# Sending a convolution's two half-precision planes through DRAM one after the other, the high one first

## Chip, core and metric

The kernel runs on one core of a Trainium2 chip. The metric is the device time of one execution in microseconds (us): the median over the runs of a kernel.

## What is computed

Sixteen images x (128 channels, 28 x 28 = 784 positions) go through a block of convolution, a block of thresholded attention and a mixture of eight experts, each added to its input:

```python
x = x + conv(group_norm(x))        # depthwise 3x3, scale and ReLU, drop channels under 4.0, 1x1, ReLU
t = tokens(x)                      # 784 tokens of 128 channels per image
t = t + attn(layer_norm(t))        # q, k, v thresholded to 0/1; causal (q.k > 0.1) @ v
t = t + moe(layer_norm(t))         # top 2 of 8 experts, 128 -> 512 -> 128, gelu
x = images(t)
```

The thresholds need nearly the accuracy of float32. The normalised image that the depthwise convolution reads is therefore held as two float16 planes, a high one (the value rounded) and a low one (what the rounding left).

## The kernel before, in words

**Steps.** The first part of the program (up to some 440 us) is a software pipeline of 19 steps, one image entering per step. Step k normalises image k ("norm"), runs the convolution of image k-1 ("cnv"), projects the tokens of image k-2 ("add"), runs the attention of image k-3 ("att") and routes image k-4 to its experts ("moe"). Steps 0 to 9 and 14 to 18 are written out; steps 10 to 13 are a loop of two turns with two steps each, in which image numbers are registers. Steps 1 to 8 also prepare the weights of one expert each. Then comes the expert stage: 105 tiles of 256 rows, and a last part that sums the two experts' rows of each token. Its first tiles need the tables that VectorE makes in step 17, right after the placing of image 13.

**Order.** Everything is written out by hand: each engine has one function `body(step)` that lists its work of a step in order, and an engine waits on semaphores. An instruction thus waits for its semaphores and for all that stands ahead of it on its own engine.

**The planes.** In step k ScalarE's `normalise` (line 866) writes xn64, `high_plane` (line 872, f16) writes the high plane into an SBUF buffer with a border of zeros (`plane`, in the profile conv_y), and GpSimd (line 525) subtracts and writes the low plane. SP, the queue that issues most DMAs, then sends both planes to DRAM (`conv_planes`, line 358, 450 KB) and reads them back as four "parts" (line 361, 225 KB each): part s holds the high plane (s = 0 and 2) or the low plane (s = 1 and 3), 32 partitions by 4 groups of channels, so that TensorE's convolution (line 607, 72 matmuls) can treat 32 channels with all of their terms at once. That is `stack_planes`; the convolution of the next step waits for all four parts.

**GpSimd** has two kinds of work in a step: the low plane (line 525) and, from step 4 on, 14 indirect DMAs (line 541, "sends") that scatter the routed image's rows to DRAM. The low plane of a step stands ahead of that step's sends and behind those of the step before.

**SP in a step**: a bias row of the weights being prepared (line 369, steps 1 to 8); in step 8 a wait until all sixteen splits of weights are done (`w_lo_ready`, VectorE's line 1270); then the finished attention block t2 of image k-3 to its place in `t2_all` (line 376, 392 KB) and a second copy of image k-1 into x1 (line 379), which VectorE's block sum of the same step (line 1184) reads; then `stack_planes`; then image k+2 into xb (line 387). The wait for the weights is there since the staged float32 weights lie in the upper part of `t2_all`, in the columns from 4352 on, which the copies of images 5 to 15 overwrite.

**ScalarE in a step**: signs of the attention's scores (line 910), square roots (933), the token normalisation (891), `normalise` (866), the copy of the turned tokens (900), the convolution's ReLU (879), the routed image's normalisation (891 again), `high_plane` (872), the high half of the routed rows (921), the high half of weights (927, 928), the second ReLU (886), two thresholds (915). **VectorE** adds the attention to its input (line 1203), splits the routed rows (1259) and weights (1270) and makes the block sum (1184). On **TensorE** a step begins, for this text, with the first matmul of line 607; behind it stand attention (691), projections (661, 640), the 1x1 convolution (619), and the next step's scores (681), of which the one for the last block of keys comes after the first 16 matmuls of line 607.

## Time and profile before

| | us |
|---|---|
| median of three runs | 821.54 |
| lowest and highest run | 815.57, 826.0 |
| the profiled execution | 828.75 |
| its span, first to last instruction | 826.8 |
| busy: TensorE | 655.6 (79%) |
| busy: VectorE | 582.1 (70%) |
| busy: ScalarE | 493.5 (60%) |
| busy: GpSimd | 477.5 (58%) |

The profile is of one execution, 2 us longer than its span. In its rows PE is TensorE, PEld TensorE's weight load, DVE VectorE, ACT ScalarE, POOL GpSimd, and SPq the queue SP; L607 is line 607 of the kernel above. Buffers appear under the name of the memory that they share: conv_y holds the planes and the stacked parts, xb_x the inputs and x1, p_area many small buffers (xt, t2 and the rows to send among them), t_all is `t2_all`. An idle time counts only where the engine is on the path that ends last. PEclk is the clock granted to TensorE, 1.00 being 2.4 GHz and 0.50 being 1.2 GHz.

### The profile page before, as it was taken

How to read it: one execution, taken by the hardware profiler on the slowest of the kernel's cores; microseconds unless marked ns; L12 is line 12 of the kernel's file. 1: busy time of each engine (PE TensorE's matmuls, PEld its weight loads, DVE VectorE, ACT ScalarE, POOL GpSimd, SP SyncE). 2: the span in 40 equal slices, each digit the busy share in tenths (PEclk: the TensorE clock that was granted, in tenths of full speed). 3: DMA queues.
4: the chain of work that ended last, by engine and by line, in shares of the span. 5: the costliest groups of instructions: out<-in, count | busy, mean ns of one | idle time of the engine just before them, and what ended most of it. 6: DMA issues, size and time to landing. Idle time of an engine off the chain costs nothing.

```text
span 826.8 us, 20777 instructions
## 1 busy us (share of the span) xinstructions
PE 655.6 (79%) x6748; PEld 511.3 (62%) x6748; DVE 582.1 (70%) x1772; ACT 493.5 (60%) x954; POOL 477.5 (58%) x488
## 2 busy tenths in 40 slices
PE   0167888888677879878787998999799999999533
PEld 0034554555444455545454887989699999999422
DVE  3356799987766878977774777795566666666757
ACT  1115578765554657766564878877577777777000
POOL 4000026666436555666666467777777777777730
PEclk9978999996887788987977999999899999999655
DMA  7933434554344554544514334455455445457997
GB/s 212 211 97 88 121 97 140 158 152 124 96 112 128 152 160 130 150 133 125 143 60 96 73 79 90 91 95 108 108 109 103 95 94 103 90 93 190 274 323 259
DMA packets 137041, 108.71 MB, mean 131 GB/s; under 512 B 98195, under 2 KB 119191, under 8 KB 136946
## 3 DMA queue, kind: packets, MB, share of 16 engines
q1 hardware_dynamic: 120034, 75.00, 37.4%
q0 software_dynamic: 13888, 26.03, 11.6%
q10 hardware_dynamic: 3024, 6.43, 2.3%
q8 instruction: 58, 0.95, 0.5%
q14 instruction: 37, 0.30, 0.2%
HBM read 45.26 MB, written 42.85 MB: 107 GB/s over the span
## 4 chain that ended last, share of the span: by engine, by line
PE 34%; DVE 16%; DMA 16%; ACT 10%; POOL 10%; issue 7%; SPq 5%; DVEq 0%; POOLq 0%; ACTq 0%
PE pair_d L805 12%; DMA conv_y<-conv_planes 5%; POOL expert_rows L551 5%; PE pair_c L788 5%; PE pair_a L607 5%; PE pair_b L788 5%; DMA out<-seen_g 4%; ACT p_area L891 4%; DMA conv_planes<-conv_y 4%; POOL dispatched_rows L541 3%; DVE xb_x L1433 2%; DVE st L1135 2%; PE pair_c L691 2%; DMA expert_rows<-conv_y,dest 2%; SPq L361 1%
## 5 line engine op out<-in xcount | busy, mean ns | idle before, releaser
L541 POOL DMA_INDIRECT dispatched_rows<-p_area,pos x224 | 216.9, 968 | 106.8 <-issue 69.1
L551 POOL DMA_INDIRECT expert_rows<-conv_y,dest x210 | 224.7, 1070 | 77.5 <-issue 60.0
L805 PE MATMUL pair_d<-w,xb_x 128*128 x2520 | 170.4, 221 | 0.0
L992 ACT ACTIVATE xb_x<-seen_g 128x512 f16<-128x512 f32 x210 | 121.0, 625 | 59.4 <-PE pair_d L805 58.4
L805 PEld LDWEIGHTS pair_d<-w,xb_x 128*128 128x128 f16 x2520 | 154.1, 99 | 2.6
L1433 DVE TENSOR_TENSOR xb_x<-seen_g,xb_x 128x512 f16<-128x512 f32 x210 | 135.7, 688 | 19.3 <-ACT xb_x L992 19.2
L607 PE MATMUL pair_a<-conv_y,p_area 128*32 128x392 f16 x1152 | 75.8, 414 | 37.4 <-DMA conv_y<-conv_planes 34.2
L525 POOL TENSOR_TENSOR conv_y<-conv_y 128x784 f16<-128x784 f32 x16 | 26.0, 1626 | 131.1 <-ACT conv_y L872 131.1
L1449 DVE TENSOR_TENSOR conv_y<-pair_d,share 128x256 f32<-128x256 f32 x105 | 44.4, 423 | 67.1 <-PE pair_d L805 66.6
L788 PE MATMUL pair_b<-xrt,w 128*128 128x256 f16 x636 | 79.4, 275 | 0.7 <-DMA xrt<-dispatched_rows 0.7
L788 PE MATMUL pair_c<-xrt,w 128*128 128x256 f16 x624 | 78.8, 278 | 0.0
L607 PEld LDWEIGHTS pair_a<-conv_y,p_area 128*32 128x32 f16 x1152 | 32.9, 114 | 65.3 <-issue 50.4
L788 PEld LDWEIGHTS pair_b<-xrt,w 128*128 x636 | 60.5, 99 | 7.6 <-issue 1.0
L788 PEld LDWEIGHTS pair_c<-xrt,w 128*128 x624 | 60.2, 100 | 7.1
L802 PE MATMUL pair_d<-b,two_rows 128*128 x210 | 46.5, 222 | 18.0 <-DVE xb_x L1433 17.8
L910 ACT ACTIVATE seen_g<-pair_a 112x784 bf16<-112x784 f32 (+2 forms) x48 | 30.6, 637 | 49.5 <-PE pair_a L681 49.4
L985 ACT ACTIVATE seen_g<-pair_b 128x512 f32<-128x512 f32 x106 | 56.8, 587 | 2.4 <-PE pair_b L788 1.6
L910 ACT ACTIVATE seen_g<-pair_c 112x672 bf16<-112x672 f32 (+1 forms) x64 | 30.1, 471 | 47.1 <-PE pair_c L681 47.0
L985 ACT ACTIVATE seen_g<-pair_c 128x512 f32<-128x512 f32 x104 | 55.8, 586 | 0.7 <-PE pair_c L788 0.6
L891 ACT ACTIVATE p_area<-pair_b,shift,rstd 112x128 f32<-112x128 f32 x112 | 40.8, 468 | 4.6 <-DVE shift L1164 4.0
L681 PE MATMUL pair_c<-p_area 128*112 128x512 bf16 (+4 forms) x80 | 27.0, 373 | 19.2 <-DVE gs L1128 16.1
L1203 DVE TENSOR_TENSOR p_area<-pair_c,xb_x 128x784 f32<-128x784 f32 x16 | 24.9, 1555 | 17.6 <-PE pair_c L691 17.2
(235 smaller groups left out, 1149.9 us busy)
## 6 DMA issues: line engine op xcount, KB each, us to landing
conv_y<-conv_planes SPq DMA_DIRECT2D x64, 225.0 KB, 4.5
xb_x<-in_x SPq DMA_DIRECT2D x32, 392.0 KB, 4.3
p_area<-expert_rows SPq DMA_DIRECT2D x12, 784.0 KB, 18.0
conv_planes<-conv_y SPq DMA_DIRECT2D x16, 450.0 KB, 3.0
t_all<-p_area SPq DMA_DIRECT2D x16, 392.0 KB, 3.0
out<-seen_g ACTq DMA_DIRECT2D x16, 392.0 KB, 10.4
t_all<-in_L_ffn_W SPq DMA_DIRECT2D x16, 256.0 KB, 6.2
dispatched_rows<-p_area,pos POOLq DMA_INDIRECT x224
```

The source lines that it names most:

```text
L541: pool.indirect_dma_start(xs, bass.IndirectOffsetOnAxis(ap=pos[:, u, t, k:k + 1].bitcast(U32), axis=0), rows[:, u, t, :].bitcast(U32), Non ...
L551: pool.indirect_dma_start(ys, bass.IndirectOffsetOnAxis(ap=dest[:, place, slot, s:s + 1].bitcast(U32), axis=0), y[:, t % STORE_DEEP, s, :] ...
L607: last = T.matmul(pa[g * GROUP_CHANNELS:(g + 1) * GROUP_CHANNELS, h * BANK:h * BANK + HALF], tap_w[:, g, tap, :], stacked_rows[:, u, g, ky ...
L788: last = T.matmul(hp[:, f * TILE:(f + 1) * TILE], w1[:, wp, bass.ds(w0 + f * P, P)], xrt[:, slot, xp, :], start=(m == 0), stop=(m == 2))
L802: T.matmul(dst, two_rows[:], b2[:, bass.ds(c0, P)], start=True, stop=False)
L805: last = T.matmul(dst, ghl[:, t % 2, gp, f * TILE + s * P:f * TILE + (s + 1) * P], w2[:, wp, bass.ds(w0 + f * P, P)], start=False, stop=(f ...
L891: last = A.activation(out_[:, t, 0:width], pair[0:TT, t * P:t * P + width], ACT.Identity, scale=rstd[0:TT, n0 + t:n0 + t + 1], bias=shift[ ...
L910: A.activation(seen[:, t * L + t * TT:(t + 1) * L], score_pair(t)[0:TT, 0:L - t * TT], ACT.Sign).then_inc(S["seen_ready"], 1)
L985: A.activation(half_of(g, t, h), hp[:, h * BANK:(h + 1) * BANK], ACT.Gelu, scale=1.0 / WSCALE).then_inc(S["g_ready"], 1)
L992: A.activation(ghl[:, t % 2, 0, h * 2 * TILE:(h + 1) * 2 * TILE], half_of(g, t, h), ACT.Copy).then_inc(S["g_hi_ready"], 1)
L1433: V.tensor_tensor(ghl[:, t % 2, 1, h * 2 * TILE:(h + 1) * 2 * TILE], gv(t, h), ghl[:, t % 2, 0, h * 2 * TILE:(h + 1) * 2 * TILE], ALU.subt ...
L1449: V.tensor_tensor(y[:, t % STORE_DEEP, :, :], pd[:, b0:b0 + 2 * P].rearrange("p (s c) -> p s c", s=2), bc_last(share[:, half, slot, :], P) ...
```

## The change

Four edits. (1) `stack_planes` is split: `stack_high` sends the high plane alone to DRAM, as soon as it is written; `stack_low` waits for that transfer, reads the parts 0 and 2 back, then waits for the low plane, sends it and reads the parts 1 and 3. Each transfer to DRAM is now 225 KB, and there is a new semaphore, `high_out`. (2) On SP `stack_high` stands ahead of the copy of t2 and the reload of x1, and `stack_low` behind them. (3) On ScalarE `high_plane` moves up to right behind `normalise`. (4) The wait for the staged weights moves from the weight step 8 to the copies that overwrite them: image 5 (step 8) waits for the first expert's two splits, image 6 (step 9) for all sixteen.

```diff
@@ -83,6 +83,8 @@
 LOGITS = NT * P
 NORMS = 2 * NT + 1
 STEPS = IMAGES + 3
+OVER_FIRST = (IMAGES * L - 2 * E * HID) // L
+assert (OVER_FIRST + 1) * L <= IMAGES * L - 2 * E * HID + HID and OVER_FIRST + 4 < 10
 LOOP_FROM, LOOP_TO = 10, IMAGES - 2
 SUM_PARTS = 7
 DVE_STEPS = {"x": 4, "norm": 7, "z": 16}
@@ -227,7 +229,7 @@
         S = {n: sem(n) for n in (
             "w_loaded", "pool_const", "w_turned", "w_copied", "consts_ready", "bn_var", "bn_root",
             "dve_taps", "taps_ready", "dve_set", "b2_split", "b2_moved",
...
             "h1_ready", "pwm_ready", "pw_ready", "h2_ready", "x1_ready",
             "stats1_ready", "stats2_ready", "var_ready", "root_ready", "norm_ready",
             "t1_ready", "xn1_ready", "xnt_ready", "xt_ready",
@@ -347,19 +349,30 @@
                 sp.wait_ge(S[name], value)
                 sp.sem_inc(S["plane_gate"], 1)
 
-            def stack_planes(i, j, u):
+            def stack_high(i, j, u):
 
                 if some(64 * j):
                     gate(f"stacked_{u}", 64 * j)
                 if some(i - 1):
                     gate("conv_ready", i - 1)
                 gate("xhi_ready", i + 1)
+                sp.dma_start(planes[u, 0], plane[:, 0, :]).then_inc(S["high_out"], 16)
+
+            def stack_low(i, u):
+
+                gate("high_out", 16 * i + 16)
+                for s in (0, 2):
+                    stack_part(s, u)
                 gate("xlo_ready", i + 1)
-                sp.dma_start(planes[u].rearrange("n c x -> c n x"), plane[:, :, :]).then_inc(S["plane_out"], 16)
+                sp.dma_start(planes[u, 1], plane[:, 1, :]).then_inc(S["plane_out"], 16)
                 gate("plane_out", 16 * i + 16)
-                for s in range(PARTS):
-                    sp.dma_start(stacked[s * GROUP_CHANNELS:(s + 1) * GROUP_CHANNELS, u, :, :],
-                                 planes[u, s % 2].rearrange("(g p) x -> p g x", p=GROUP_CHANNELS)).then_inc(S[f"stacked_{u}"], 16)
+                for s in (1, 3):
+                    stack_part(s, u)
+
+            def stack_part(s, u):
+
+                sp.dma_start(stacked[s * GROUP_CHANNELS:(s + 1) * GROUP_CHANNELS, u, :, :],
+                             planes[u, s % 2].rearrange("(g p) x -> p g x", p=GROUP_CHANNELS)).then_inc(S[f"stacked_{u}"], 16)
 
             def body(step):
                 j = step.j
@@ -367,19 +380,23 @@
                     n = step.k - WEIGHTS_FROM
                     sp.wait_ge(S["w_mean"], n + 1)
                     sp.dma_start(staged[P - 1:P, 0, n, :], a["L1_ffn_b1"][n:n + 1]).then_inc(S["b1_loaded"], 16)
-                    if n == E - 1:
-                        sp.wait_ge(S["w_lo_ready"], 2 * E)
+                if step.image(0):
+                    stack_high(*step.image(0))
                 if step.image(3):
 
                     i, _, u = step.image(3)
                     sp.wait_ge(S["t2_ready"], i + 1)
+                    if isinstance(i, int) and i == OVER_FIRST:
+                        sp.wait_ge(S["w_lo_ready"], 2)
+                    if isinstance(i, int) and i == OVER_FIRST + 1:
+                        sp.wait_ge(S["w_lo_ready"], 2 * E)
                     sp.dma_start(t2_all[:, bass.ds(i * L, L)], t2[:, u, :]).then_inc(S[f"t2_kept_{u}"], 16)
 
                     if not isinstance(i, int) or i + 2 < IMAGES:
                         sp.dma_start(x1[:, u, :], x_img[bass.ds(i + 2, 1)].rearrange("a c l -> c (a l)")).then_inc(S[f"again_{u}"], 16)
                 if step.image(0):
-                    i, j, u = step.image(0)
-                    stack_planes(i, j, u)
+                    i, _, u = step.image(0)
+                    stack_low(i, u)
                 if step.image(0) and (not isinstance(step.k, int) or step.k + 2 < IMAGES):
 
                     i, _, u = step.image(0)
@@ -948,6 +965,7 @@
                     norm_rows(xn, pb, 0, range(NT), "xn1_ready")
                 if norm:
                     normalise(norm[0], norm[2])
+                    high_plane(norm[0])
                 if add:
                     copy_xt(add[0])
                 if cnv:
@@ -956,9 +974,6 @@
                     if some(moe[0]):
                         act.wait_ge(S["lo_ready"], moe[0])
                     norm_rows(xf, pd, NT, range(NT), "xn2_ready", P - 1)
-                if norm:
-                    high_plane(norm[0])
-                if moe:
                     high_rows(*moe)
                 if with_weights(step):
                     high_weights(step.k - WEIGHTS_FROM)
```

SP's rows of step 8 before; conv_planes<-conv_y sends the planes, conv_y<-conv_planes reads a part, t_all<-p_area is t2, the first xb_x<-in_x is x1's reload and the last one the next image:

```order
L369 DMA t_all<-in_L_ffn_b 1x512 [waits w_mean]
L376 DMA t_all<-p_area 128x784 [waits t2_ready,w_lo_ready]
L379 DMA xb_x<-in_x 128x784
L358 DMA conv_planes<-conv_y 128x2x900 [waits stacked_0,conv_ready,xhi_ready,xlo_ready]
L361 DMA conv_y<-conv_planes 32x4x900 [waits plane_out]
L361 DMA conv_y<-conv_planes 32x4x900 x3
L387 DMA xb_x<-in_x 128x784 [waits xn_ready]
```

and the rows of the same step now:

```order
L382 DMA t_all<-in_L_ffn_b 1x512 [waits w_mean]
L359 DMA conv_planes<-conv_y 128x900 [waits stacked_0,conv_ready,xhi_ready]
L393 DMA t_all<-p_area 128x784 [waits w_lo_ready,t2_ready]
L396 DMA xb_x<-in_x 128x784
L374 DMA conv_y<-conv_planes 32x4x900 [waits high_out]
L374 DMA conv_y<-conv_planes 32x4x900
L367 DMA conv_planes<-conv_y 128x900 [waits xlo_ready]
L374 DMA conv_y<-conv_planes 32x4x900 [waits plane_out]
L374 DMA conv_y<-conv_planes 32x4x900
L404 DMA xb_x<-in_x 128x784 [waits xn_ready]
```

The high plane's transfer now stands ahead of the wait for t2 and the weights, two parts behind x1's reload, and the low plane's transfer and the other two parts behind these. Step 9 has the same order, with the full wait at t2.

ScalarE's rows of step 9 before, from the token normalisation to the routed rows' high half; line 872 is the high plane:

```order
L891 ACTIVATE p_area<-pair_b,shift,rstd 112x128 [waits xnt_ready,norm_ready]
L891 ACTIVATE p_area<-pair_b,shift,rstd 112x128 x6
L866 ACTIVATE conv_y<-xb_x,shift,gs 128x784 [waits xlo_ready]
L900 ACTIVATE p_area<-pair_b 128x784 [waits xnt_ready,v_ready]
L879 ACTIVATE conv_y<-pair_a,bn 128x784 [waits conv_ready,pw_ready]
L891 ACTIVATE p_area<-pair_d,shift,rstd 112x127 [waits lo_ready]
L891 ACTIVATE p_area<-pair_d,shift,rstd 112x127 x6
L872 ACTIVATE conv_y<-conv_y 128x28x28 [waits xn_ready,plane_out]
L921 ACTIVATE p_area<-p_area 112x7x128 [waits xn2_ready,sent_1]
```

and now, where line 889 is the high plane:

```order
L908 ACTIVATE p_area<-pair_b,shift,rstd 112x128 [waits xnt_ready,norm_ready]
L908 ACTIVATE p_area<-pair_b,shift,rstd 112x128 x6
L883 ACTIVATE conv_y<-xb_x,shift,gs 128x784 [waits xlo_ready]
L889 ACTIVATE conv_y<-conv_y 128x28x28 [waits xn_ready,plane_out]
L917 ACTIVATE p_area<-pair_b 128x784 [waits xnt_ready,v_ready]
L896 ACTIVATE conv_y<-pair_a,bn 128x784 [waits conv_ready,pw_ready]
L908 ACTIVATE p_area<-pair_d,shift,rstd 112x127 [waits lo_ready]
L908 ACTIVATE p_area<-pair_d,shift,rstd 112x127 x6
L938 ACTIVATE p_area<-p_area 112x7x128 [waits xn2_ready,sent_1]
```

The high plane has moved ahead of the copy of the turned tokens, the ReLU and the routed image's normalisation. The orders on TensorE, VectorE and GpSimd are as before.

## Rows read from the trace of the kernel before

**Rows 1.** Chain that ended last, steps 11 and 12: start us, us, what.

```profile
296.60 1.63 POOL conv_y L525
...
298.31 3.02 DMA conv_planes<-conv_y
...
301.41 0.34 SPq L361
...
302.76 5.61 DMA conv_y<-conv_planes
```

**Rows 2.** Timeline, TensorE: start, us, line; in brackets the idle before and its releaser.

```profile
42.07 0.52 PE L607 MATMUL pair_a<-conv_y,p_area 128*32 128x392 f16 x4 [10.97 <-DMA conv_y<-conv_planes]
...
61.62 0.52 PE L607 MATMUL pair_a<-conv_y,p_area 128*32 128x392 f16 x4 [1.52 <-DMA conv_y<-conv_planes]
...
201.21 0.52 PE L607 MATMUL pair_a<-conv_y,p_area 128*32 128x392 f16 x4 [0.64 <-ACT seen_g L910]
...
233.88 0.52 PE L607 MATMUL pair_a<-conv_y,p_area 128*32 128x392 f16 x4 [5.64 <-DMA conv_y<-conv_planes]
...
308.51 0.85 PE L607 MATMUL pair_a<-conv_y,p_area 128*32 128x392 f16 x8 [2.30 <-DMA conv_y<-conv_planes]
...
332.30 0.87 PE L607 MATMUL pair_a<-conv_y,p_area 128*32 128x392 f16 x16 [1.12 <-DMA conv_y<-conv_planes]
...
401.74 1.23 PE L607 MATMUL pair_a<-conv_y,p_area 128*32 128x392 f16 x16 [3.37 <-DMA conv_y<-conv_planes]
```

**Rows 3.** Groups of waits, TensorE and SP: total us, times, longest.

```profile
PE pair_a L607 <- DMA conv_y<-conv_planes: 34.2, 10, 11.0
...
SPq L376 <- DVE w L1270: 8.8, 1, 8.8
```

**Rows 4.** Timeline, VectorE, step 8: the block sum.

```profile
222.64 1.03 DVE L1184 SCALAR_TENSOR_TENSOR xb_x<-conv_y,gs,xb_x 128x784 f32<-128x784 f32 x1 [4.24 <-DMA xb_x<-in_x]
```

**Rows 5.** Timeline, step 13 (first send: step 12): ScalarE, TensorE, GpSimd.

```profile
337.38 0.83 ACT L900 ACTIVATE p_area<-pair_b 128x784 f32<-128x784 f32 x1 [0.35 <-PE pair_b L635]
...
341.49 0.89 ACT L872 ACTIVATE conv_y<-conv_y 128x784 f16<-128x784 f32 x1
...
351.14 0.30 PE L681 MATMUL pair_c<-p_area 128*112 128x224 bf16 x1
...
325.31 0.94 POOL L541 DMA_INDIRECT dispatched_rows<-p_area,pos  x1 [2.71 <-DVE p_area L1259]
...
342.62 1.64 POOL L525 TENSOR_TENSOR conv_y<-conv_y 128x784 f16<-128x784 f32 x1
...
346.96 0.94 POOL L541 DMA_INDIRECT dispatched_rows<-p_area,pos  x1 [2.70 <-DVE p_area L1259]
```

**Rows 6.** Instructions of lines 358, 376 and 361, in that order: DMA to landing.

```profile
DMA to landing us min/median/max: 2.8/3.0/7.9
...
DMA to landing us min/median/max: 2.7/3.0/4.7
...
DMA to landing us min/median/max: 3.1/4.5/6.6
```

**Rows 7.** Stretches (us, busy times, PEclk, DMA share, GB/s): conv starts of steps 4, 7, 11, 13.

```profile
105.50:127.50 22.00, 18.40 (x166) 11.74 (x166) 21.05 (x77) 16.56 (x32) 7.22 (x6) 1.00 0.43 128
...
175.00:201.20 26.20, 22.58 (x166) 15.31 (x167) 21.49 (x80) 16.65 (x33) 16.84 (x17) 0.79 0.47 136
...
283.80:308.50 24.70, 20.54 (x164) 12.75 (x165) 19.62 (x79) 15.63 (x30) 15.02 (x17) 0.78 0.50 143
...
332.30:354.40 22.10, 16.95 (x168) 11.38 (x172) 20.17 (x82) 15.67 (x30) 13.42 (x15) 1.00 0.55 155
```

**Rows 8.** Timeline, SP: the first image's parts.

```profile
35.47 1.77 SPq L361 DMA_DIRECT2D conv_y<-conv_planes  x4
```

**Rows 9.** Stretches of step 10: DMA share and GB/s at the end.

```profile
270.00:272.00 2.00, 1.96 (x9) 0.92 (x7) 1.93 (x4) 2.00 (x6) 0.00 (x0) 1.00 0.86 263
...
272.00:274.00 2.00, 2.00 (x7) 1.10 (x6) 1.93 (x4) 1.85 (x3) 1.61 (x1) 1.00 0.01 2
```

More of the change, by code:

```diff
@@ L229, in build @@
             "dve_taps", "taps_ready", "dve_set", "b2_split", "b2_moved",
-            "x_loaded_0", "x_loaded_1", "again_0", "again_1", "gstat_ready", "gmean_ready", "gvar_ready", "xn_ready", "xhi_ready", "xlo_ready", "plane_out", "stacked_0", "stacked_1", "tile_gate", "plane_gate", "conv_ready",
+            "x_loaded_0", "x_loaded_1", "again_0", "again_1", "gstat_ready", "gmean_ready", "gvar_ready", "xn_ready", "xhi_ready", "xlo_ready", "high_out", "plane_out", "stacked_0", "stacked_1", "tile_gate", "plane_gate", "conv_ready",
             "h1_ready", "pwm_ready", "pw_ready", "h2_ready", "x1_ready",
```

## Prediction

> **What bounds the kernel now.** Of the profile I read the share of each engine first: TensorE is the busiest, but its stalls are not spread evenly, so no share decides. The chain that ended last runs, between 200 and 405 us, again and again through the same pieces: GpSimd's low plane, the transfer to conv_planes, the four transfers to conv_y, the convolution [rows 1]. The tail that ends in step 12 takes 10.3 us: the low plane ends at 298.2, the transfer of both halves takes 298.31 to 301.33, the four parts are issued from 301.41 on, 0.45 apart, and the convolution starts at 308.51 [rows 1, 2].
>
> The groups of waits give it a price: TensorE waited ten times, 34.2 us, for the stacked planes [rows 3]. I then looked at each convolution's start [rows 2]. The first two waits (10.97 and 1.52) belong to the start-up; the other eight, 21.7 us, lie in steps 9 to 16 (233.88, the first, 5.64; 401.74, the last, 3.37). In step 8 there is none: there the gap is 0.64 and ends with ScalarE. From 201.21 to 401.74 I call the start of step k's convolution C(k).
>
> Step 8 shows a second stall. The queue SP waited 8.8 us for line 1270, VectorE's split of staged weights [rows 3], so t2 and x1's reload went out late, and VectorE's block sum waited 4.24 us for that reload [rows 4].
>
> **The change, part by part.**
>
> *The finer wait.* In step 8 the copy of image 5 needs only expert 0's split, long done, so t2 and x1 go out as in other steps and the 4.24 us vanish. SP is also free for the planes then, so C(9)'s wait of 5.64 falls to the 0.64 of step 8. Both lie on the path, one behind the other: -4.2 - 5.0 = **-9.2 us**. The full wait is now in step 9, some 20 us after the last split: nothing.
>
> *High plane earlier on ScalarE.* Line 872 takes 0.89 [rows 5] and now stands ahead of the copy of line 900, where ScalarE idles 0.35 in step 13 at full clock. The copy is 0.54 later, and I charge the step 0.5 at full clock (none of it is sure to be hidden). Where the clock is low, TensorE hands over later and ScalarE idles longer there: nothing. In steps 3 to 8 ScalarE's row of work is the same in sum; I take +1.0 us for these six (ends 0 and 6 x 0.89 = 5.3; nearer to 0, as what stands at the end of the step, line 915, is no later).
>
> *How early the low plane can be.* Not as early as the high one. GpSimd works in order, and ahead of a step's low plane stand the 14 sends of the step before. In step 13 they run from 325.31 on, 17.3 us, and line 525 starts at 342.62, when they end [rows 5]: moving the high plane (it ended at 342.38) would have brought nothing there. So this queue is what is late next.
>
> *The tail behind the low plane.* The last transfer shrinks from 450 to 225 KB. Landing takes at least 2.8 us for 450 KB and 2.7 for 392 KB [rows 6]; bytes hardly matter, and the same slope gives 2.4: I take 2.5 (ends 1.5, half, and 3.0). Then two parts instead of four: the second is issued 0.45 after the first and lands in 3.1 to 5.6 [rows 1, 6]; I take 4.0. With 0.35 between these pieces and up to the convolution the tail is 7.3 us (5.4 to 9.4) instead of 10.3.
>
> *Period by GpSimd's queue.* The first send of step 13 is at 346.96, C + 14.7 [rows 2, 5]; with 0.5 for the later copy 15.2. From C(k): 15.2 to the first send, 17.3 sends, 1.64 low plane, 7.3 tail, and that is C(k+2). Period (15.2 + 17.3 + 1.64 + 7.3) / 2 = 20.7 us at full clock. In step 12 the first send is at C + 16.8 (325.31 less 308.51): 21.5.
>
> *Period by the compute chain.* In step 13, at full clock (1.00) [rows 7], the last score before the next convolution ends at 351.44 [rows 5]; with the gap of 0.64 the convolution could start at 352.08, 19.8 us after 332.30, 20.3 with the 0.5. In step 11 (granted 0.78, 24.7 us long) [rows 7] the wait is 2.30, which shows at 308.51 [rows 2], so 24.7 - 2.3 + 0.64 = 23.0. That is 2.7 us for 0.22 of the clock, 12.3 for a whole unit.
>
> *Which clock.* Step 11, with its wait, has 0.78; of the steps with none two show 1.00 (105.5 to 127.5) and 0.79 (175.0 to 201.2) [rows 7]. Their middle, 0.90, is my value: compute 21.5, GpSimd no more, so 21.5 us a step. By the Trainium skill (TensorE: Matmul & The Clock Gate, HAM oscillation) it is waits for DMA between bursts that throw the clock back; step 13, at 1.00 and without a long gap until its end, agrees, and by the rule alone the period would be 20.7.
>
> C(9) to C(16) is 167.86 us now [rows 2] and 7 x 21.5 = 150.5 after: **-17.4 us** (-23 at 20.7; -7 at 23.0).
>
> *Start-up.* Here the split costs. The first planes land 7.9 us after issue, behind the weights [rows 6], and the first part was issued at 35.47 [rows 8]. Now only the high half lands then, SP issues parts 0 and 2, then the low half at 36.5, which lands at 39 to 41 behind these parts; parts 1 and 3 then need 4.6, so the first convolution starts at 43.7 to 45.8, not 42.07: **+2.5 us**. The second one's wait, 1.52 against 0.64 [rows 2], goes, since image 1's planes no longer wait for image 0's convolution: **-0.9**.
>
> *DMA traffic.* The early parts, 450 KB, now go out beside t2 and the reload, 784 KB. At 270 to 272 us, on t2 and the reload, the engines moved 263 GB/s, and at 272 to 274 they stood idle (share 0.01) [rows 9]; such idle time takes the parts. Cover gone: see rival 2.
>
> **Sum.** -9.2 + 1.0 - 17.4 + 2.5 - 0.9 = -24.0. The expert stage starts from the tables that VectorE makes right behind step 17's placing; nothing in it is changed, and it shifts as a whole. The profiled execution took 828.75 us, so 804.75. It lies 0.9% above the median shown (821.54); the same 24.0 from that median gives 797.5, my forecast. Measurement tells about 2% from no change, that is 805.1.
>
> **Rivals.**
> 1. *Better than forecast: full clock and a short tail.* Tail 5.4 gives GpSimd's queue (15.2 + 17.3 + 1.64 + 5.4) / 2 = 19.8, and compute's 20.3 decides: 7 x (23.98 - 20.3) = 25.8 instead of 17.4, so 789. For it: step 13. Against: the clock of 0.79 in a step without that wait.
> 2. *The low plane queues behind the early parts.* t2, reload and two parts are 1.23 MB in one queue, issued from about C + 6 on (a microsecond after the copy of line 900, which stands at C + 5.1 [rows 5]). At 263 GB/s they take 4.7 us, at half that 9.4, and are gone at C + 11 to 15; the low plane is issued at C + 15.2 + 17.3 + 1.64 - 21.5 = 12.6. Up to 2.8 us late, half of it per step, on top of 21.5 and of lower clock for longer waits: a period of 22.5 to 23.5, 3 to 10 us gained in place of 17.4, so 805 to 812. The Trainium skill (DMA: Bandwidth & Descriptors, Queues, rings and completion order) says that a queue's descriptors are taken in order and that a semaphore's increment lands only after earlier writes of that DMA engine. For it: transfers up to 7.9 us [rows 6]; against: the idle 2 us at 272 [rows 9].
> 3. *Only the finer wait pays.* If GpSimd's queue and the tail leave the period at 24, the sum is -9.2 + 2.6 = -6.6: 815. For it: line 525 already waits for sends in step 13. Against: a shorter tail is worth half its 3 us per step whatever comes before.
> 4. *Slower than before: the clock.* If waits stay short but many and TensorE runs at its lower level (1.2 of 2.4 GHz) for most of steps 9 to 15, the compute chain decides: 20.3 + 12.3 x (1 - clock). It is slower than before once the period is over 24.9, at a mean clock under 0.63. At 0.6 it is 25.2: 7 x 1.2 - 6.6 = +1.8, so 823. For it: the four steps of rows 7, between 0.78 and 1.00, show how much hangs on it. Against: the lowest is 0.78, with the waits in.
>
> **How the numbers follow.** Forecast 0.62 (790 to 805), rival 1 0.10, rival 2 0.18, rival 3 0.06, rival 4 0.04, half of that over 2%. Faster by over 2%: 0.72; within: 0.26; slower: 0.02. The start-up, -0.9 to +5 with its ends, and the six steps of 0 to 5.3 lie within these bands. Range 787 to 812: it takes in rival 1 but for its best, and rival 2; what is outside is rivals 3 and 4 and a tail of rival 1.
>
> **What would show it.** Right: the wait for conv_planes in steps 9 to 16 under 1 us each; in step 8 no wait of the block sum; GpSimd's line 525 starting right at the end of the sends and no longer idle for ScalarE; C(9) to C(16) near 150; the first convolution some 2.5 us later. Wrong: line 525 still waiting for ScalarE, low-plane transfers over 4 us, first sends later than C + 17, or a clock under 0.8 in steps without waits.

## The result and the profile after

The changed kernel took 787.5 us (median of ten runs, 780.87 to 793.25), the kernel before 820.65 beside it (ten runs, 815.57 to 828.4): a ratio of 0.9583, interval 0.9544 to 0.9623, faster by 33 us. Forecast were 24.0 and 797.5 us; 787.5 lies at the very end of the range given. The profiled execution took 789.02 us, its span 787.1. Ratios leave out executions that took over 1.5% more than the fastest of their kernel, and the profiles of e7, e8 and e13 below are of such executions.

Behind the change line 607 (the convolution) is line 624, 872 (high plane) 889, 525 (low plane) 542, 541 (sends) 558, 361 (parts) 374, 376 (t2) 393, 1184 (block sum) 1199, 589 (weight mean) 606, 915 (thresholds) 932, 619 (1x1 convolution) 636, 661 and 640 (projections) 678 and 657, 900 (copy of the turned tokens) 917, 891 (normalisations) 908; line 359 sends the high plane, 367 the low one. Starts of convolutions on TensorE, to be laid beside [rows 2]:

```profile
43.18 5.52 PE L624 MATMUL pair_a<-conv_y,p_area 128*32 128x392 f16 x72 [12.38 <-DMA conv_y<-conv_planes]
59.92 3.35 PE L624 MATMUL pair_a<-conv_y,p_area 128*32 128x392 f16 x56
...
197.80 0.87 PE L624 MATMUL pair_a<-conv_y,p_area 128*32 128x392 f16 x16 [0.51 <-ACT seen_g L927]
...
219.78 0.87 PE L624 MATMUL pair_a<-conv_y,p_area 128*32 128x392 f16 x16 [0.63 <-ACT seen_g L927]
...
302.40 0.87 PE L624 MATMUL pair_a<-conv_y,p_area 128*32 128x392 f16 x16 [0.67 <-DMA conv_y<-conv_planes]
...
347.60 0.89 PE L624 MATMUL pair_a<-conv_y,p_area 128*32 128x392 f16 x16 [2.44 <-DMA conv_y<-conv_planes]
...
368.57 0.87 PE L624 MATMUL pair_a<-conv_y,p_area 128*32 128x392 f16 x16 [0.50 <-ACT seen_g L927]
```

These starts cut both spans into stretches. "Forecast" is the prediction's term for each; its +1.0 for steps 3 to 8 stands whole in the row C(3) to C(8).

| stretch (us) | before | after | difference | forecast |
|---|---|---|---|---|
| start to C(1) | 42.1 | 43.2 | +1.1 | +2.5 |
| C(1) to C(3) | 41.8 | 44.5 | +2.7 | -0.9 |
| C(3) to C(8) | 117.4 | 110.1 | -7.3 | +1.0 |
| C(8) to C(9) | 32.7 | 22.0 | -10.7 | -9.2 |
| C(9) to C(16) | 167.9 | 148.8 | -19.1 | -17.4 |
| C(16) to the end | 425.1 | 418.5 | -6.6 | 0 |

The last row belongs to that one execution of before: in the other fifteen profiles of this study C(16) to the end took 414.0 to 421.0. Without it the rows sum to -33.3; the medians differ by 33.15.

The groups of waits, and what the block sum waited for, beside [rows 3, 4]:

```profile
PE pair_a L624 <- DMA conv_y<-conv_planes: 16.5, 4, 12.4
...
DVE xb_x L1199 <- DVE gs L1196: 0.3, 2, 0.2
```

Of the 16.5 us 12.4 are the start-up; steps 9 to 16 keep three waits, 4.1 us, of which 2.44 lie in the step that ends at 347.60. The block sum waits for no DMA any more. The chain into that convolution, beside [rows 1]:

```profile
340.11 2.83 DMA conv_planes<-conv_y
...
343.02 0.30 SPq L374
...
343.37 4.09 DMA conv_y<-conv_planes
...
347.60 0.88 PE pair_a L624 x15
```

Transfer 2.8, parts 4.1, the tail from the end of the low plane (340.02) 7.6 us: 2.5, 4.0 and 7.3 were forecast. In steps 9 to 15 the tail was 7.2 to 9.0; the parts' landing fell to this (beside [rows 6]):

```profile
DMA to landing us min/median/max: 2.7/3.8/6.4
```

GpSimd around step 13, beside [rows 5]:

```profile
313.48 0.98 POOL L558 DMA_INDIRECT dispatched_rows<-p_area,pos  x1 [0.30 <-issue]
314.47 1.65 POOL L542 TENSOR_TENSOR conv_y<-conv_y 128x784 f16<-128x784 f32 x1
318.08 0.94 POOL L558 DMA_INDIRECT dispatched_rows<-p_area,pos  x1 [1.96 <-DVE p_area L1274]
321.63 0.94 POOL L558 DMA_INDIRECT dispatched_rows<-p_area,pos  x1 [2.60 <-issue]
```

The low plane starts 0.01 us after the last send: the queue of sends decides, as the prediction said. The 2.60 us between the first and second send of step 13 were not in its sum; more on them below. Stretches of steps 4, 7, 12 and 13 (us, busy PE, PEld, DVE, ACT, POOL, then PEclk, DMA share, GB/s), beside [rows 7]:

```profile
109.10:131.30 22.20, 18.55 (x166) 11.61 (x166) 21.07 (x77) 16.68 (x32) 7.32 (x7) 1.00 0.42 128
...
175.70:197.80 22.10, 18.30 (x167) 11.73 (x167) 21.01 (x77) 16.57 (x32) 15.42 (x16) 1.00 0.53 156
...
281.50:302.40 20.90, 17.06 (x165) 11.40 (x166) 19.60 (x75) 15.79 (x30) 14.94 (x16) 1.00 0.56 164
302.40:323.50 21.10, 17.07 (x164) 11.38 (x164) 20.00 (x77) 15.79 (x30) 13.48 (x14) 1.00 0.57 160
```

Two things are to be seen. Step 7 has no plane wait in either kernel, yet 26.2 us at a clock of 0.79 became 22.1 at 1.00, with TensorE busy 18.30 instead of 22.58. And VectorE is now busy 19.60 of 20.9 us (94%) in step 12 and 20.00 of 21.1 (95%) in step 13, where it was 19.62 of 24.7 (79%) in step 11 and 20.17 of 22.1 (91%) in step 13 [rows 7]. The chain of work that ended last says the same: from C(9) to C(16) DMA transfers had 31% of it and VectorE 5%, and now 5% and 41%. So VectorE is the likeliest limit that remains; no kernel with less work on it was run.

Why did the clock change in steps 5 to 7? The weight means, the last matmuls of these steps' preparation, before (line 589), in step 5 with the first and the last of TensorE's projections ahead of them:

```profile
134.07 1.78 PE L661 MATMUL pair_c<-w_t,p_area 128*112 128x128 f32 x14 [0.46 <-DVE p_area L1203]
...
138.63 1.48 PE L640 MATMUL pair_b<-p_area,w_t 128*128 128x512 f32 x4
142.43 1.84 PE L589 MATMUL pair_b<-t_all,avg_all 128*128 128x512 f32 x2 [2.31 <-ACT p_area L915]
...
189.93 1.55 PE L589 MATMUL pair_b<-t_all,avg_all 128*128 128x512 f32 x2 [2.31 <-ACT p_area L915]
```

and after (line 606):

```profile
138.40 1.75 PE L678 MATMUL pair_c<-w_t,p_area 128*112 128x128 f32 x14 [0.98 <-ACT p_area L917]
...
143.06 1.48 PE L657 MATMUL pair_b<-p_area,w_t 128*128 128x512 f32 x4
146.25 1.10 PE L606 MATMUL pair_b<-t_all,avg_all 128*128 128x512 f32 x2 [1.71 <-ACT p_area L932]
...
190.68 1.10 PE L606 MATMUL pair_b<-t_all,avg_all 128*128 128x512 f32 x2 [1.77 <-ACT p_area L932]
```

TensorE stands idle there until ScalarE's thresholds are done. These are no earlier than they were: in steps 5 to 7 the weight mean starts 14.9 to 15.0 us behind C(k) before and 14.9 to 15.2 after. What moved is TensorE's own work ahead of it. The high plane now stands ahead of the copy of the turned tokens, the copy is later, and the projections wait for it: in step 5 (C(5) is 127.54 before, 131.35 after) they start at C(5) + 7.05 instead of 6.53 and end at C(5) + 13.19 instead of 12.57. So the gap is 1.71 to 1.77 us where it was 2.31.

Before, the clock fell to its lower level (1.2 GHz) behind each of the three gaps, at 142.6, 166.5 and 190.4, and the means took 1.55 to 1.84 us instead of 1.10. After, the clock stays. The gap of 2.31 us in step 4 of before was not followed by a fall.

### The profile page after: what moved, and what is told of

The parts are those of the page before. It is cut to its first block, busy times and chain, and to the rows that moved or that the text cites. A ratio compares the mean times of both kernels' runs of the same rounds, so it can differ in the third digit from the quotient of the medians.

```text
span 787.1 us, 20812 instructions
## 1 busy us (share of the span) xinstructions
PE 633.6 (80%) x6748; PEld 500.2 (64%) x6748; DVE 577.7 (73%) x1772; ACT 495.0 (63%) x954; POOL 480.5 (61%) x488
## 4 chain that ended last, share of the span: by engine, by line
PE 31%; DVE 26%; POOL 12%; issue 11%; ACT 7%; DMA 7%; SPq 4%; DVEq 0%; POOLq 0%; ACTq 0%
PE pair_d L822 11%; POOL expert_rows L568 9%; PE pair_c L805 5%; PE pair_b L805 4%; DVE st L1150 4%; POOL dispatched_rows L558 3%; DMA expert_rows<-conv_y,dest 2%; ACT p_area L908 2%; PE pair_a L624 2%; DVE xb_x L1448 2%; DMA conv_planes<-conv_y 2%; DMA w<-expert_rows 2%; DVE p_area L1274 2%; DVE p_area L1204 1%; DVE gs L1188 1%
## 5 line engine op out<-in xcount | busy, mean ns | idle before, releaser
L1448 DVE TENSOR_TENSOR xb_x<-seen_g,xb_x 128x512 f16<-128x512 f32 x210 | 135.6, 687 | 19.2 <-ACT xb_x L1007 16.7
L1464 DVE TENSOR_TENSOR conv_y<-pair_d,share 128x256 f32<-128x256 f32 x105 | 44.4, 423 | 69.9 <-PE pair_d L822 69.4
L624 PE MATMUL pair_a<-conv_y,p_area 128*32 128x392 f16 x1152 | 63.5, 361 | 22.9 <-DMA conv_y<-conv_planes 16.5
L624 PEld LDWEIGHTS pair_a<-conv_y,p_area 128*32 128x32 f16 x1152 | 29.4, 103 | 44.3 <-issue 29.5
L927 ACT ACTIVATE seen_g<-pair_a 112x784 bf16<-112x784 f32 (+2 forms) x48 | 30.6, 637 | 39.5 <-PE pair_a L698 39.2
L927 ACT ACTIVATE seen_g<-pair_c 112x672 bf16<-112x672 f32 (+1 forms) x64 | 30.1, 471 | 19.2 <-PE pair_c L698 18.0
L678 PE MATMUL pair_c<-w_t,p_area 128*112 128x128 f32 x224 | 29.7, 287 | 14.0 <-ACT p_area L917 13.3
L678 PEld LDWEIGHTS pair_c<-w_t,p_area 128*112 128x112 f32 x224 | 26.7, 185 | 19.8 <-DVE p_area L1218 16.8
```

The source lines that it names most:

```text
L624: last = T.matmul(pa[g * GROUP_CHANNELS:(g + 1) * GROUP_CHANNELS, h * BANK:h * BANK + HALF], tap_w[:, g, tap, :], stacked_rows[:, u, g, ky ...
L678: last = T.matmul(pc[0:TT, t * P:(t + 1) * P], xt[:, t * TT:(t + 1) * TT], w_t[:, 2, :], start=True, stop=True)
L927: A.activation(seen[:, t * L + t * TT:(t + 1) * L], score_pair(t)[0:TT, 0:L - t * TT], ACT.Sign).then_inc(S["seen_ready"], 1)
L1448: V.tensor_tensor(ghl[:, t % 2, 1, h * 2 * TILE:(h + 1) * 2 * TILE], gv(t, h), ghl[:, t % 2, 0, h * 2 * TILE:(h + 1) * 2 * TILE], ALU.subt ...
```

## The experiments

C are stretches of the profile as above; each ratio is to runs of the kernel before on the same chip, since chips and series differ (before took 817.83 to 827.15 us in the first three series, 814.66 in the last).

| kernel | ratio [interval] | C(1)-C(3) | C(3)-C(8) | C(8)-C(9) | C(9)-C(16) |
|---|---|---|---|---|---|
| before | 1 | 41.8 | 117.4 | 32.7 | 167.9 |
| the change | 0.9583 [0.9544, 0.9623] | 44.5 | 110.1 | 22.0 | 148.8 |
| e1 early high plane alone | 0.9892 [0.9816, 0.9968] | 44.0 | 112.6 | 29.2 | 164.3 |
| e2 finer wait alone | 0.9907 [0.9857, 0.9957] | 40.3 | 117.3 | 24.1 | 168.1 |
| e3 both, no split | 0.9857 [0.9785, 0.9930] | 39.6 | 113.7 | 21.7 | 163.9 |
| e4 before with filler | 0.9983 [0.9934, 1.0031] | 39.9 | 115.6 | 30.5 | 164.2 |
| e5 change, high plane late | 0.9996 [0.9955, 1.0037] | 41.8 | 119.7 | 22.3 | 173.5 |
| e6 change, planes behind x1 | 0.9727 [0.9671, 0.9784] | 44.4 | 112.1 | 21.3 | 163.3 |
| e7 change, earlier low plane | 0.9508 [0.9458, 0.9559] | 44.1 | 111.9 | 21.1 | 150.4 |
| e8 change, wider gap | 0.9564 [0.9502, 0.9627] | 44.5 | 115.1 | 21.6 | 152.2 |
| e9 change, coarse wait | 0.9734 [0.9690, 0.9778] | 39.2 | 110.4 | 30.1 | 150.2 |
| e10 the change again | 0.9580 [0.9534, 0.9625] | 44.4 | 111.2 | 20.8 | 149.4 |
| e11 both planes first | 0.9577 [0.9532, 0.9622] | 44.5 | 110.9 | 21.3 | 149.5 |
| e12 split and finer wait | 0.9861 [0.9815, 0.9907] | 39.1 | 123.1 | 22.1 | 158.7 |
| e13 change, late in steps 0-2 | 0.9614 [0.9565, 0.9662] | 42.2 | 114.0 | 21.7 | 150.7 |
| e14 e11, late in steps 0-2 | 0.9642 [0.9597, 0.9687] | 40.7 | 111.3 | 21.3 | 149.0 |

### Each part alone: e1, e2, e3

**e1**: before, with edit (3) alone.

```diff
                 if norm:
                     normalise(norm[0], norm[2])
+                    high_plane(norm[0])
...
-                if norm:
-                    high_plane(norm[0])
```

> The kernel before with ScalarE's move alone: the high plane right behind normalise, both planes still sent together, the coarse wait kept. Clock theory: moving the high plane makes TensorE's queries of steps 5 to 7 some 0.6 us later while ScalarE's thresholds stay, so the gap ahead of the weight mean shrinks from 2.31 to about 1.7 us, the granted clock no longer falls there, and steps 5 to 7 last about 22.2 us each in place of 23.7, 23.8 and 26.2: 7 us. On top, in steps 9 to 16 the low plane starts when the sends end and not when ScalarE is done: period (15.2 to 16.8 + 17.3 + 1.64 + 10.3)/2 = 22.2 to 23.0 in place of 24.0, 7 to 12 us. Sum 14 to 19, so 802 to 807. Work theory (the clock has no part; the gain in steps 5 to 7 came with the other edits): 7 to 12 us, 809 to 814, with steps 5 to 7 as before. Chance theory (the two profiled executions differed by luck): steps 5 to 7 show dips of the clock again.

Steps 3 to 7 got 4.8 us shorter with no other part of the change, at a clock of 0.90 to 1.00 where before showed 0.79 to 1.00; the gaps ahead of the weight mean are 1.71, 1.77 and 1.54 us in steps 5 to 7. So that gain comes from the ScalarE order alone. C(9) to C(16) gained 3.6.

**e2**: before, with edit (4) alone (the two finer waits of the diff in place of the one).

> The kernel before with the finer wait for the weights alone. All theories: only step 8 changes, 32.7 us to some 22 to 24; 9 to 11 us less, 810 to 812. Were the wait for the weights hidden, it would be 820.

C(8) to C(9) fell by 8.6 us, and no other stretch of the table moved by more than 1.5.

**e3**: before with edits (3) and (4), the planes still in one piece.

> Finer wait and early high plane, but both planes sent together behind t2 and x1, four parts after them (the split undone). Tail 10.3 in place of some 8: if GpSimd's queue sets the period of steps 9 to 16, half of the difference per step comes back, 7 x 1.2 = 8 us, and the wait for the stacked planes shows again: 793 to 798. If the compute chain sets it with room to spare, 788 to 790. If the split is worth its whole tail in each step, 7 x 2.3 = 16: 804.

The gains of e1 and e2 come together, if not in full (C(3) to C(8) -3.7, C(8) to C(9) -11.0), and C(9) to C(16) stays at 163.9: gaps alternate, 0.7 then 3 to 5 us, with tails of 10.4 to 12.3. The other 15 us of that stretch need edits (1) and (2), the split and its order on SP.

### The clock: e4 and e8

**e4**: before, with twelve unread matmuls into a free bank ahead of the weight mean in steps 3 to 8, so that TensorE does not stand idle there.

```diff
                 pe.wait_ge(S["stage_loaded"], 32 * E)
+                if n >= 2:
+                    pe.wait_ge(S["h2_ready"], n)
+                    for _ in range(12):
+                        T.matmul(pd[:, 0:120], ident[:], ident[:, 0:120], start=True, stop=True)
```

> The kernel before with nothing moved, but with 12 matmuls of 120 columns that nobody reads in TensorE's gap ahead of the weight mean, in steps 3 to 8, once the second ReLU is done (some 1.5 of the 2.3 us). Clock theory: the clock stays at 1.00 there, steps 5 to 7 last 22 to 22.5 us, 4 to 7 us less in all, 814 to 817. Work theory: no gain, 820 to 822, as the extra matmuls stand in an idle time and nothing else is earlier.

Stretches of its steps 4 and 7:

```profile
103.50:126.60 23.10, 21.09 (x194) 14.41 (x198) 21.15 (x78) 16.58 (x32) 8.17 (x7) 1.00 0.42 127
173.00:196.30 23.30, 21.09 (x192) 14.41 (x193) 21.24 (x78) 16.58 (x32) 15.42 (x16) 1.00 0.52 149
```

Step 7 went from 26.2 us at 0.79 to 23.3 at 1.00, though TensorE had more to do. What the filler itself costs is read in step 4, which had the upper clock anyway: 23.1 less 22.0, 1.1 us. Five steps less 5 x 1.1 are 115.6 - 5.5 = 110.1, just what the changed kernel takes there. So work in this gap is enough to keep the clock, with no instruction moved. That the gap alone is enough to lose it is not shown (step 4 of before, and e8). The total did not move clear of noise, since the filler itself costs 5.5 us.

**e8**: the change, with one unread copy of 512 columns ahead of the thresholds on ScalarE in steps 5 to 7.

```diff
+                if isinstance(step.k, int) and 5 <= step.k <= 7:
+                    A.activation(xrt[:, 0, :, :].rearrange("p n c -> p (n c)"), xn64[:, 0:512], ACT.Identity)
                 if add:
```

> The changed kernel with one ScalarE copy of 512 columns that nobody reads (some 0.6 us) ahead of the thresholds of steps 5, 6 and 7, so that TensorE's gap ahead of the weight mean grows from 1.7 to about 2.3 us. Clock theory: the granted clock falls there again, and the three steps cost 6 to 9 us more: 793 to 797. Work theory: 3 x 0.6 = 1.8 us more: 788 to 790, clock 1.00 in these steps.

The gaps were 2.23, 2.34 and 2.06, and only the first was followed by a fall of the clock (at 147.2). Steps 5 to 7 took 71.5 us, 5.1 more; part of it are waits of 1.01 and 0.73 us ahead of line 636 in steps 6 and 7, which the changed kernel does not have and which the trace ascribes to nothing. It fits neither number, and the ratio shows no loss. A gap of this size invites the fall but does not force it.

### The order of the queues: e5, e6, e12

**e6**: the change, with `stack_high` behind t2 and x1's reload on SP.

```diff
-                if step.image(0):
-                    stack_high(*step.image(0))
...
-                    i, _, u = step.image(0)
+                    i, j, u = step.image(0)
+                    stack_high(i, j, u)
                     stack_low(i, u)
```

> The changed kernel with SP sending the high plane behind t2 and x1 instead of ahead of them. If what pays is only that the last transfer and the last parts are smaller, 787 to 790: the early parts still go out some 2 us before the low plane is due. If the parts 0 and 2 then stand ahead of the low plane in the queue, tail 2 us longer, half of it per step: 794 to 796.

C(9) to C(16) took 163.3: 14.5 us of the change's gain hang on that order. Its step 10 (start us, us, what):

```profile
249.84 0.86 ACT L888 ACTIVATE conv_y<-conv_y 128x784 f16<-128x784 f32 x1
...
252.67 0.50 SPq L391 DMA_DIRECT2D t_all<-p_area  x1
...
254.62 0.33 SPq L359 DMA_DIRECT2D conv_planes<-conv_y  x1
255.33 1.63 POOL L541 TENSOR_TENSOR conv_y<-conv_y 128x784 f16<-128x784 f32 x1
258.60 0.80 SPq L374 DMA_DIRECT2D conv_y<-conv_planes  x2
259.51 0.37 SPq L367 DMA_DIRECT2D conv_planes<-conv_y  x1
263.40 0.78 SPq L374 DMA_DIRECT2D conv_y<-conv_planes  x2
```

and step 12 of the changed kernel:

```profile
288.02 0.34 SPq L359 DMA_DIRECT2D conv_planes<-conv_y  x1
288.73 0.51 SPq L393 DMA_DIRECT2D t_all<-p_area  x1
...
290.48 0.83 SPq L374 DMA_DIRECT2D conv_y<-conv_planes  x2
293.52 1.63 POOL L542 TENSOR_TENSOR conv_y<-conv_y 128x784 f16<-128x784 f32 x1
295.25 0.34 SPq L367 DMA_DIRECT2D conv_planes<-conv_y  x1
297.87 0.79 SPq L374 DMA_DIRECT2D conv_y<-conv_planes  x2
```

In e6 the high plane is written at 250.70 and sent at 254.62, behind t2; SP then waits for it to land (258.60) and sends the low plane, ready at 256.96, only at 259.51, 2.55 us late. Its transfer takes 3.9 us. In the changed kernel the low plane is sent 0.10 after it is written and takes 2.6. So in this step SP's own waiting in program order costs more than the slower transfer.

**e5**: the change with the high plane as late on ScalarE as before (e1's edit undone).

> The changed kernel with ScalarE's move undone: split, SP's order and finer wait kept, the high plane again behind the routed image's normalisation. Clock theory: the gap ahead of the weight mean is 2.31 us again and steps 5 to 7 show the clock's dips, 73 to 74 us for the three in place of 66.4: 7 us. In steps 9 to 16 the low plane ends at C + 12 to 14.7 as before and the tail is some 7.6, so C + 20 to 22: 0 to 7 us more than the changed kernel. Sum 794 to 802. Work theory: steps 5 to 7 stay at 22 each, and only steps 9 to 16 are longer, 787 to 794.

No gain at all, which I did not expect. Step 10:

```profile
265.73 0.33 SPq L359 DMA_DIRECT2D conv_planes<-conv_y  x1
265.81 1.62 POOL L542 TENSOR_TENSOR conv_y<-conv_y 128x784 f16<-128x784 f32 x1 [4.57 <-ACT conv_y L889]
266.67 0.54 SPq L393 DMA_DIRECT2D t_all<-p_area  x1
...
269.11 0.36 SPq L367 DMA_DIRECT2D conv_planes<-conv_y  x1
274.47 0.78 SPq L374 DMA_DIRECT2D conv_y<-conv_planes  x2
```

GpSimd waits 4.57 us for ScalarE again, t2 stands behind a late high plane, and the low plane, ended at 267.43, goes out at 269.11 behind t2, the reload and two parts, and takes 5.4 us. Tails are 10.2 to 12.2 in steps 9 to 15. This is rival 2's mechanism. By the Trainium skill (DMA: Bandwidth & Descriptors, Queues, rings and completion order) a queue's descriptors are taken up in order; 5.4 us behind 1.23 MB, against 2.6 where the last transfer ahead landed 0.6 us after the issue, agrees.

**e12**: e5 with e6's order on SP, so that split and finer wait stand alone.

> The split of the planes and the finer wait alone: the high plane as late on ScalarE as before, and on SP both planes behind t2 and the reload. Theory A (the order of SP decides: the parts of the high plane, which wait for its transfer, stand ahead of the low plane's transfer, so a late high plane holds the low one back and halving its bytes saves nothing): the tail from the end of the low plane to the convolution stays 9.5 to 11 us, C(9) to C(16) 164 to 169, C(8) to C(9) 22 to 24, ratio 0.985 to 0.995. Theory B (half the bytes behind the low plane shorten the tail wherever the high plane is, as the forecast's 7.3 us has it): tail 7 to 8.5, C(9) to C(16) 155 to 160, ratio 0.975 to 0.982.

Tail (9.2 to 9.9 but for 6.7 in step 14) and ratio came out as theory A has them, the stretch C(9) to C(16), 158.7, as theory B. The split thus saves some 9 us there even with a late high plane, so theory A is too strict; C(3) to C(8), 123.1 us with the clock down at 140.8, 168.1 and 195.5, took most of that back. That e12, with its late high plane, beats e6 in C(9) to C(16) (158.7 and 163.3) is not explained.

### The finer wait inside the change: e9, and the change again: e10

**e9**: the change with `sp.wait_ge(S["w_lo_ready"], 2 * E)` back at the head of step 8 and the two finer waits out.

> The changed kernel with the one wait for all sixteen splits of weights put back at the head of step 8 on SP. Theory A (the finer wait is worth the same inside the change as alone, where it shortened C(8) to C(9) by 8.6 us): C(8) to C(9) 31 to 33 us instead of 22.0, the rest unchanged, so 9 to 11 us more than the changed kernel, a ratio of 0.970 to 0.973. Rival B (with the high plane early and a shorter tail the late transfers of step 8 are mostly hidden): 26 to 28 us, 4 to 6 us more, ratio 0.963 to 0.966.

**e10**: the changed kernel itself.

> The changed kernel itself, unchanged, beside the others of this series. If its profiled execution of before was typical: ratio 0.954 to 0.963, no granted clock below 1.00 in steps 3 to 7, C(3) to C(8) 110 us, C(9) to C(16) 148 to 151. If the full clock of steps 3 to 7 was luck of that execution: dips there, C(3) to C(8) 114 to 117, in which case the shortfall of the forecast in these steps is not the kernel's.

e10 repeats the result: 0.9580, upper clock from step 4 to 7, 149.4. e9 took 12.6 us more on the same chip (797.13 and 784.50), with 30.1 in place of 20.8 us from C(8) to C(9). The start of its step 9:

```profile
222.17 1.20 PE L622 MATMUL pair_a<-conv_y,p_area 128*32 128x392 f16 x16 [2.02 <-DMA conv_y<-conv_planes]
```

and of its groups of waits the block sum's (us, times, longest):

```profile
DVE xb_x L1197 <- DMA xb_x<-in_x: 6.3, 1, 6.3
```

The block sum waits 6.3 us there, so little of the coarse wait is hidden: theory A.

### What limits it now: e7, e11

**e7**: the change with the next step's low plane ahead of the last 4 of the 14 sends. **e11**: e7 with both planes' transfers on SP ahead of t2 and the reload, all four parts behind them.

```diff
                 for t in range(NT):
+                    if t == NT - 2 and (not isinstance(step.k, int) or step.k + 1 < IMAGES):
+                        low_plane(step.k + 1)
                     send_rows(u, t)
```

> The changed kernel with the low plane of the next step moved on GpSimd ahead of the last four of a step's 14 sends, so that it starts when the high plane is there and not when the sends end. If the compute chain now sets the period (the convolution's gap of 0.5 to 0.75 ends with ScalarE), only step 14, where the sends are interrupted at the loop's end and TensorE waits 2.44 us, gains: 784 to 787. If GpSimd's queue still sets it, as my forecast's two bounds 0.3 us apart would allow, another 0.7 us per step: 779 to 783.

> The changed kernel with the next step's low plane ahead of the last 4 of the 14 sends on GpSimd and, on SP, both planes' transfers ahead of t2 and x1's reload (all four parts behind these). Theory A (with GpSimd's queue out of the way the compute chain sets the period, 20.6 to 20.8 at full clock, and what was late in steps 13 to 15 was the low plane's transfer behind t2, the reload and two parts): C(9) to C(16) 144 to 146, 3 to 5 us less than the changed kernel, ratio 0.952 to 0.955. Rival B (t2 and the reload, now 2 us later, make the block sum wait): a wait of 1 to 2 us of the block sum in each step, periods 21.5 to 22.5, C(9) to C(16) 151 to 157, ratio 0.960 to 0.968. Rival C (four parts, 900 KB, in one burst behind t2 and the reload land late): waits for conv_planes of 2 us or more in each step, 155 or more.

In e7 the low plane ends 8 to 9 us behind C(k) instead of 11.5 to 16.5; steps 9 to 12 take 20.6 to 20.8 at a clock of 0.92 to 1.00, but from step 13 on waits of 1.86 to 2.73 for the planes return: the low plane's transfer stands behind t2, the reload and two parts, and takes 6.3 to 6.7 us there, 5.8 to 6.1 in steps 10 to 12. e11 removes these too; TensorE waits for planes only in the start-up. Steps 10, 11 and 14:

```profile
238.50:259.20 20.70, 17.32 (x165) 11.31 (x165) 19.40 (x75) 15.75 (x30) 14.89 (x16) 1.00 0.59 165
259.20:280.30 21.10, 17.38 (x168) 11.37 (x172) 19.63 (x75) 15.81 (x30) 15.29 (x16) 1.00 0.62 165
...
322.10:347.50 25.40, 18.75 (x164) 12.49 (x165) 20.17 (x78) 15.80 (x31) 19.64 (x19) 0.87 0.44 127
```

With no plane wait and the clock at 1.00 a step still takes 20.2 to 21.1, VectorE busy for 93% of it. So the planes set the period no longer, and the changed kernel is already there (20.8 on average without step 14); that VectorE sets it is read from its share and its part of the chain, and no run tried it. Step 14's 25.4 follows the pause behind the first send of step 13, here 5.3 us. Neither kernel is clearly faster than the change: e11's ratio is the same, e7's interval overlaps.

### The start-up: e13, e14

**e13**: the change with the high plane late in steps 0 to 2 only. **e14**: e11 with the same.

```diff
                     normalise(norm[0], norm[2])
-                    high_plane(norm[0])
+                    if not (isinstance(step.k, int) and step.k <= 2):
+                        high_plane(norm[0])
...
+                if norm and isinstance(step.k, int) and step.k <= 2:
+                    high_plane(norm[0])
```

> The changed kernel with the high plane late on ScalarE in steps 0 to 2 alone, early from step 3 on. Theory A (the early second convolution leaves TensorE idle for 3.4 us in step 2 and its clock falls; that is the loss of the start-up): C(1) to C(3) 39 to 42 us instead of 44.5, C(3) to C(8) 110 to 111 as in the changed kernel, so 2 to 5 us less, ratio 0.952 to 0.956. Rival B (the clock's low stretches between 50 and 85 us come with the start-up whatever the order): C(1) to C(3) 44 to 45, ratio 0.957 to 0.960. Rival C (the fall of the clock in steps 3 to 7 belongs to what stands ahead of them, not to the gap ahead of the weight mean): dips in steps 5 to 7, C(3) to C(8) 115 or more.

> The kernel with both planes ahead of t2 on SP and the low plane ahead of the last 4 sends, with the high plane late in steps 0 to 2 alone. By theory A: C(1) to C(3) 39 to 42, the later steps as in that kernel (C(9) to C(16) 145 to 150 with one interrupted step at the loop's end), ratio 0.951 to 0.956, the lowest of all. By rival B no different from it, 0.957.

C(1) to C(3) was 42.2 and 40.7 instead of 44.5, as theory A has it in number, but no ratio went down. In e13 the clock fell once, in step 6 behind a gap of 1.77 (114.0 us from C(3) to C(8)); in e14 it held, so rival C is not borne out. e3 and e9, with an early high plane throughout, also had 39.6 and 39.2: how much the start-up costs varies between executions, and what decides it stays open. The clock alone does not: from C(1) to C(3) before, the change and e13 each spent 17.1 us at the lower level, and took 41.8, 44.5 and 42.2.

## Why the prediction was right in part, and where it failed

**The step that failed** is the term "+1.0 us for these six" for ScalarE's order in steps 3 to 8. It counted the moved instruction as work and weighed ends of 0 and 5.3. Measured were -7.3 (e10: -6.2; e1, the move alone: -4.8), from a quantity left out. The prediction's own readings held: the copy of the turned tokens is later, and line 915 at the end of the step hardly is. What it did not look at lies between the two: with TensorE's projections 0.6 to 0.7 us later and the thresholds where they were, the gap ahead of the weight mean shrinks from 2.31 us to 1.71 or 1.77, and TensorE keeps its upper clock. The delay that was charged as a cost is what closed the gap. The prediction had the row for it: step 7 at 0.79 with no plane wait [rows 7], used to guess a clock for later steps, and not asked where that 0.79 came from. That is 8.3 of the 9.3 us missing; the other terms' errors nearly cancel.

**Which clock.** For steps 9 to 15 0.90 was taken; they had 0.96 on average. The line fitted to the compute chain, 20.3 + 12.3 x (1 - clock), held: for the six steps without the pause, at 0.97, it gives 20.7, and they took 20.8. Seven of them would have saved 22 us; step 14 took 24.1 and brought it to 19.1. The pause of 2.60 us stood in the trace of before too (behind the send at 346.96 [rows 5]) and was overlooked.

**GpSimd's queue and the tail.** First sends at C + 14.2 to 16.7 (15.2 forecast), low plane at the end of the sends, tail 7.2 to 9.0 (7.3): the pieces held. But e5 and e6 show that the tail is short only because the high plane is written early and stands ahead of t2 on SP. The prediction gave the early high plane no worth beyond the queue of sends ("would have brought nothing there"); with the split and the high plane ahead of t2 it carries 25 us of C(9) to C(16) (e5 against the change). With both planes behind t2 it brings nothing there (163.3 in e6, 158.7 in e12): it is the order on both engines that pays, not the move by itself.

**The finer wait.** -9.2 forecast, -10.7 measured, -8.6 alone, 9.3 in C(8) to C(9) against e10 when put back: right.

**Start-up.** +2.5 and -0.9 forecast, +1.1 and +2.7 measured. The second convolution did start without a wait, but TensorE then ran into ScalarE, which was not ready:

```profile
66.69 0.89 PE L652 MATMUL pair_b<-ident,p_area 112*128 112x112 f32 x7 [3.41 <-ACT p_area L908]
...
69.27 3.33 PE L678 MATMUL pair_c<-w_t,p_area 128*112 128x128 f32 x14 [0.89 <-ACT p_area L917]
72.39 2.82 PE L657 MATMUL pair_a<-p_area,w_t 128*128 128x512 f32 x4
```

It stood idle for 3.41 us and the clock was at its lower level from 68.4 to 75.3: line 678 took 3.33 us instead of 1.75, line 657 2.82 instead of 1.48. Before had as much time at the lower level, in one piece from 50.5 to 67.6, so the wait for ScalarE is shown and the clock's share of the 2.7 us is not.

**The rivals.** Rival 1's time (789) was met by luck: no tail of 5.4, and the clock gave most in steps where it had not been looked for. Rival 2 is real (e5; in e6 it is SP's waiting in front of it) and kept off by the order on SP and ScalarE. Rivals 3 and 4 fall: nothing in steps 3 to 15 was below a clock of 0.86.

## What to carry to other kernels

When an instruction moves on one engine, price not only its own time but the gaps that it opens or closes on TensorE: a step that is slow at a low clock with no wait in it has a cause some microseconds earlier. Here the split transfer paid in full only with its first half both ready early and sent ahead of t2: C(9) to C(16) took 148.8 us so, 173.5 with the half late, 163.3 with it behind t2, 158.7 with both. Parts of the change, alone or in pairs, gave 0.9 to 1.4%, and all together 4.2%. Look for one-off pauses in the trace before averaging over steps.

## What the hardware showed that was not expected

- The clock followed idle gaps far shorter than I had thought of. Over the sixteen profiles, weight means of steps 4 to 7: with a gap of at most 1.54 us ahead the clock did not fall within 7 us in any of 28, with 1.71 to 1.77 in 1 of 17, with 2.06 to 2.34 in 13 of 19 (never in step 4). So a gap of this size makes the fall likely, and something else has a say. The Trainium skill (TensorE: Matmul & The Clock Gate, HAM oscillation) tells of the clock going back when TensorE waits between bursts; the trace agrees, though TensorE waited for ScalarE here and not for a DMA.
- Every profile has one pause in GpSimd's sends that the trace ascribes to nothing, always between the first and second send of step 13: 2.6 us in fourteen, 5.0 and 5.3 in e14 and e11. In the changed kernel a packet of an instruction queue moved at 322.35, but the pause had ended at 321.63, and in the kernel before no such packet moved from 346 to 352, around its pause. So that does not explain it, and the cause stays open.
